# Projecting the x tiles in steps 4 to 22 of an adjacency scan in place of steps 4 to 30

### What is the reference?

```python
def reference(x, adj, W_q, b_q, W_k, b_k, W_v, b_v, ...):
    y = _layernorm(x)                     # (4096, 512)
    q, k, v = y @ W_q.T + b_q, y @ W_k.T + b_k, y @ W_v.T + b_v
    z = q @ k.T / sqrt(512) * adj         # about 4 ones in each row of adj
    z = where(z == 0.0, -10000.0, z)
    x = x + relu(softmax(z, axis=1) @ v)
    x = x + ffn(_layernorm(x))            # light FFN for all, heavy FFN for 512 routed tokens
    return x
```

### Which lines change?

The x tiles are spread over 19 steps in place of 27. The scatter of the first 16 records comes behind the last x tile in GpSimd's program, in place of three at a time between x tiles, and the low halves of the weights follow it. ScalarE makes the high halves of the weights in steps 26 and 28 in place of 10 and 11, and copies the queries of step s-2 ahead of the transposed tiles of step s.

```diff
 ADJ = 4
-FIRST_X, X_STEPS = 4, 27
+FIRST_X, X_STEPS = 4, 19
 X_STEP = [FIRST_X + t * X_STEPS // NT for t in range(NT)]
 STEPS = NT + 3
 RANK0_STEP = HALF + 1
-SCATTER0_STEP = X_STEP[HALF - 1] + 4
-PER_SCATTER = 3
 RECORDS0_STEP = NT - 2
...
                     low_rows(t)
-                    if t == 10:
-                        low_wv()
-                    if t == 12:
-                        low_light()
-                    n = PER_SCATTER * (X_STEP[t] - SCATTER0_STEP)
-                    if X_STEP[t] != X_STEP[t - 1] and 0 <= n < HALF:
-                        for m in range(n, min(HALF, n + PER_SCATTER)):
-                            scatter(m)
+                for m in range(HALF):
+                    scatter(m)
+                low_wv()
+                low_light()
                 pool.wait_ge(rank_out, 16 * HALF)
...
+                    for t in x_at(step - 2):
+                        leave_q(t)
                     for t in x_at(step):
                         leave_turned(t)
-                    if step == 10:
+                    if step == 26:
                         split_wv()
-                    if step == 11:
+                    if step == 28:
                         split_light()
-                    for t in x_at(step - 2):
-                        leave_q(t)
```

### Where does the old version spend its time?

One profiled execution on the slowest core, in us unless ns is written; L12 is line 12 of the kernel. 1 busy time (PEld: TensorE's weight loads), 2 busy tenths in 40 slices (PEclk: granted clock), 3 DMA queues, 4 the chain that ended last, 5 costly groups with the idle time before them and its releaser, 6 DMA issues. The chain is left out here.

```text
span 902.1 us, 10476 instructions
## 1 busy us (share of the span) xinstructions
PE 673.7 (75%) x3209; PEld 325.5 (36%) x3209; DVE 590.7 (65%) x1685; ACT 464.5 (51%) x707; POOL 448.9 (50%) x426
## 2 busy tenths in 40 slices
PE   5666666666950567789988899997399888685796
PEld 2423333332420223234434344443154444332342
DVE  4897875888974446688685988754234698666311
ACT  3768697966860224356564677675257700154100
POOL 2254466589517777777666675740100244344000
PEclk9868878978885688899999999998599998797898
DMA  9999999999938656699977787312478476530000
GB/s 339 398 398 397 328 333 395 410 387 411 387 135 244 196 178 178 178 290 320 227 238 260 247 287 241 103 66 82 163 277 292 160 267 203 194 105 0 1 24 23
DMA packets 82821, 211.22 MB, mean 234 GB/s; under 512 B 13124, under 2 KB 14148, under 8 KB 82760
## 3 DMA queue, kind: packets, MB, share of 16 engines
q1 hardware_dynamic: 59784, 139.60, 41.9%
q0 software_dynamic: 22976, 70.90, 25.9%
HBM read 166.85 MB, written 43.61 MB: 233 GB/s over the span
## 5 line engine op out<-in xcount | busy, mean ns | idle before, releaser
L864 POOL DMA_INDIRECT y_src<-qytab,idx x160 | 164.3, 1027 | 56.3 <-issue 46.3
L452 DVE FIND_INDEX8 raw<-ones,adj_sb 128x8 uint32<-128x1032 f32 x128 | 154.5, 1226 | 0.0
L903 PE MATMUL u_bank<-y_src,diag 128*128 128x512 f32 x320 | 146.2, 604 | 4.2 <-ACT diag L965 4.2
L1058 DVE CUSTOM_DVE_ANT_0 dot_junk<-own_src,y_src,rk 128x512 f32<-128x512 f32 x160 | 110.4, 749 | 54.4 <-DMA y_src<-qytab,idx 52.6
L564 ACT ACTIVATE counted_junk<-adj_sb 128x4096 f16<-128x4096 uint32 x32 | 115.9, 3622 | 14.6 <-DMA adj_sb<-in_adj 14.6
L921 PE MATMUL o_bank<-wv,mix_t 128*128 128x512 f16 x384 | 98.7, 412 | 29.3 <-DVE mix_t L1090 29.3
L687 PE MATMUL ps_q<-m_hl,y_t 128*128 128x512 f16 x384 | 104.0, 410 | 12.5 <-ACT q L581 6.6
L1613 POOL DMA_INDIRECT out<-res,tok x32 | 31.8, 995 | 105.1 <-DVE res L1677 102.3
L903 PEld LDWEIGHTS u_bank<-y_src,diag 128*128 128x128 f32 x320 | 59.4, 194 | 68.3 <-issue 67.8
L386 POOL TENSOR_SCALAR y<-xg,mv,rstd 128x512 f32<-128x512 f32 x32 | 66.7, 2085 | 32.2 <-DMA qytab<-y 31.6
L667 PE MATMUL ps_t<-ident,y_rows 128*128 128x128 f16 x256 | 23.9, 248 | 62.1 <-POOL y_rows L391 62.1
(11 more groups left out here) (340 smaller groups left out, 1235.7 us busy)
## 6 DMA issues: line engine op xcount, KB each, us to landing
adj_sb<-in_adj SPq DMA_DIRECT2D x32, 2048.0 KB, 12.1
xg<-in_x SPq DMA_DIRECT2D x8, 1024.0 KB, 13.0
qytab<-y SPq DMA_DIRECT2D x32, 256.0 KB, 10.9
qytab<-q SPq DMA_DIRECT2D x32, 256.0 KB, 10.4
x1tab<-x SPq DMA_DIRECT2D x32, 256.0 KB, 4.1
y2ttab<-y_t SPq DMA_DIRECT2D x32, 256.0 KB, 3.6
res<-y2ttab SPq DMA_DIRECT2D x8, 1024.0 KB, 5.9
res<-x1tab SPq DMA_DIRECT2D x8, 1024.0 KB, 6.1
```

Source lines behind the costliest of these rows:

```text
L452: last = dve.max_index(raw[:, t // GROUP % 2, t % GROUP, r * FIRST:(r + 1) * FIRST], ones8[:, :], adj_sb[:, t % ADJ, r, :])
L864: pool.indirect_dma_start(out=y_src[:, c % RING, :], out_offset=None, in_=qy_rows, in_offset=bass.IndirectOffsetOnAxis(ap=idx[:, u, n:n + ...
L903: pe.matmul(u_bank[b][:, :], diag[:, (CHUNK0[u] + n) % DIAGS, :], y_src[:, (CHUNK0[u] + n) % RING, :], start=(n == 0), stop=False, skip_gr ...
L1058: dve.tensor_tensor_reduce(out=dot_junk[:, c % JUNK], in0=own_src[:, u % QR, 0], in1=y_src[:, c % RING], scale=1.0, scalar=rk[:, TILES[u], ...
```

### What were the times without the change?

| what | before |
|---|---|
| time, median of 3 runs | 898.53 us (895.43 to 903.25) |
| profiled execution: time, span | 903.86 us, 902.1 us |
| mean granted TensorE clock | 0.874 |
| first copy of an x tile's high half on ScalarE starts | 44.97 us |
| 45 to 100 us: DMA, GB/s; granted clock | 375; 0.71 |
| 150 to 200 us: DMA, GB/s; granted clock | 395; 0.90 |
| 200 to 250 us: DMA, GB/s; granted clock | 400; 0.86 |
| busy from 45 to 250 us: TensorE, VectorE, ScalarE, GpSimd | 139.1, 169.4, 160.4, 129.6 us |
| projections ps_q (12 products a tile), whole span | 104.0 us in 384 |
| transposes ps_t (8 a tile), whole span | 23.9 us in 256 |
| search for ones on VectorE (4 a step), whole span | 154.5 us in 128 |
| VectorE's wait for x groups, 45 to 256 us | 19.5 us in 5 waits |

### Did it help?

The kernel now needs 4.7% more time.

The kernel with the change took 944.83 us, the median of six runs (942.84 to 947.32); the kernel before took 901.32 us in the six runs beside them. The ratio is 1.0472, with a 95% interval of 1.0442 to 1.0502: slower by 43.5 us. The profiled execution after has a span of 944.4 us, where that of before had 902.1 us.

A forecast was written before the change was run, and what follows sets the result against it. The prediction took the adjacency scan, about 45 to 269 us, to be bound by its DMA bytes. It summed +20 us of chain, less 8 gained, to about +11 us: 909 us, range 888 to 926.

The forecast's parts named there:

- likeliest case: Whole kernel: slower by over 1%, chance 0.50, against 0.33 for within 1% and 0.17 for faster by over 1%.
- The chain of the y stores: Adjacency scan, paired x tiles: GpSimd waits for a store four tiles back, delaying later work; net +20 us.
- the cost of the packed steps, +42 us: Adjacency scan: about six couples of consecutive paired steps, each 23 us where bytes alone need about 16, cost 42 us.
- about 16: Adjacency scan: the us in which the bytes alone would let two steps pass, against 23 us with the chain.
- The nine last steps, free of x, ... give back some 22: End of the adjacency scan: nine steps without x run at VectorE's 5 us in place of 7.5, returning some 22 us.
- the shorter tail: From the last scan's end to the next stage, 12.5 us: key choice needs about 8, so 4 us could go.
- The idle DMA shortens landings: Adjacency scan: DMA left idle by the chain lets transfers land sooner, offsetting part of the 42 us; no separate size given.
- The gains of 8 us: Adjacency scan and its tail: about 4 us from moving the weight splits plus 4 us from the tail.
- The 4 us for the splits: Scan stretch from 100 to 150 us: moving the weight splits out lifts 365 GB/s towards 398, about 4 us.
- The other side as forecast: Adjacency scan: four adjacency buffers hide the chain, bytes stay the limit, only 8 to 10 us gain remains: 889 us.

### Why was the prediction wrong?

The forecast was 909 us, 888 to 926; the change took 944.8. A loss was its likeliest case, but the loss came four times as large as it said.

**The main cause of the loss** is that two x tiles in a step leave less time between a transfer and the next use of its buffer than the transfer takes to land. Landings take 10.3 us for y, 10.6 for q and 12.6 for an x group, with four, four and two buffers. With six buffers for y and q and three for x, and nothing else changed, the changed kernel took 900.1 us, a ratio of 0.9983 (0.9957 to 1.0009) to the kernel before.

**The chain of the y stores.** The forecast named it: a store that has to land before GpSimd may normalise the tile four later, then low halves, transposes, products, ScalarE's copy. The trace shows this chain, and the runs show that it is enough: with only the y ring left at four buffers, and six for q and three for x, the kernel took 945.9 us, 46 more than with all three deeper. But it was only one of three. ScalarE also waited 45.6 us for q stores, where it had waited 1.7, and VectorE 62.7 us for x groups, where it had waited 19.5; the forecast priced neither. Left short alone, the q ring cost 31 us (931.0) and the x ring 25 (925.1). They stand behind each other: with the third x buffer and nothing else the kernel took 943.0 us, and only with all of it 900.1.

**The step that failed: the cost of the packed steps, +42 us, counted from "about 16" us for two steps by bytes alone.** About 8 us a step is the pace of the kernel before, whose steps carry fewer bytes. From ScalarE's first to its last copy of an x tile's high half there are 18 intervals after the change and 26 before. They took 252.5 - 43.2 = 209.3 us after and 252.2 - 45.0 = 207.2 before, which is 7.97 us each. So the packed steps cost 209.3 - 18 x 7.97 = 66 us more, and not 42.

- Bytes: with all rings deeper, at the pace of the bytes, the packed steps took 209.9 - 45.0 = 164.9 us, 9.16 us each. That is 18 x (9.16 - 7.97) = 21 us more than the old pace, for the bytes that had moved into them. The forecast put this at nothing.
- Waits: 209.3 - 164.9 = 44 us. That this lies so near the 42 is in part luck, as the 42 was counted from the old pace and from one ring of three.

**"The nine last steps, free of x, ... give back some 22"** came about as said, and was no gain. From the last high half to the next stage it took 59.8 us after and 16.6 before, while eight more steps lay there (one of the nine was free of x before, too). At the old pace these eight take 64 us, so they gave back 16.6 + 64 - 59.8 = 21 us, the shorter tail among it. That only pays for the 21 us of bytes in the packed steps: with the waits gone the kernel took 900.1 us, and stands beside the kernel before and not 20 us under it. The forecast's own sum was 42 - 22 - 8 = 12 us, which it gave as 11. Measured it is 66 - 21 = 45 us; the first high half came 1.8 us earlier, and the next stage began 43.5 us later.

**"The idle DMA shortens landings"** did not hold by anything that counts: y stores went from 10.9 to 10.3 us, q stores from 10.4 to 10.6.

There is a plain way to see the loss in the two traces. The last high half was made at 252.5 us after and at 252.2 before: in the same time, 32 x tiles were done with 19 steps of the adjacency in place of 27. The steps left over came on top. The last copy in the trace before, in that after, and in that with all rings deeper (start us, us, instruction):

```profile
252.21 0.67 ACT L570 ACTIVATE y_rows<-y 128x512 f16<-128x512 f32 x1
```

```profile
252.51 0.62 ACT L564 ACTIVATE y_rows<-y 128x512 f16<-128x512 f32 x1
```

```profile
209.94 0.62 ACT L581 ACTIVATE y_rows<-y 128x512 f16<-128x512 f32 x1
```

**The gains of 8 us.** The shorter tail came as forecast: 8.4 us from the last search to the next stage in place of 12.5. The 4 us for the splits did not show. With all rings deeper the stretch from 100 to 150 us moved 364 GB/s, as before the change (365). With 27 steps as before and only the splits moved and ScalarE's copies reordered, that stretch did rise, from 363 and 367 to 390 and 414 GB/s, but the kernel took 905.7 us, a ratio of 1.0043 (1.0019 to 1.0067): VectorE waited 11.5 us for the last x tile's products, where it had waited 3.9.

**The other side as forecast**, that the chain hides behind the four adjacency buffers and only gains remain, at 889 us, fell too: even without the waits the time is 900.1.

Why landings are long: the profile shows 256 KB stores landing in 10.3 us here, and stores of the same size (x1tab) in 4.4 us in the next stage, where the 2 MB adjacency loads are done. The Trainium skill, in "DMA: Bandwidth & Descriptors", section "Issuing engines are not separate DMA queues", says that all transfers run on the same 16 engines and interleave, whoever started them; these two landings agree with it, though no run held all else equal. By the Trainium skill's "SBUF — State Buffer", section "The DMA setup-cost knee", a transfer costs about 2 us plus its bytes at 436 GB/s, an estimate of 2.6 us for 256 KB; the 10.3 us measured here are four times that, and the measurement decides.

What stays open: with 27 steps, whether the moved splits or ScalarE's new order cost the 4 us; with 19 steps, how much of the wait for q stores the new order makes, which copies the queries, and so waits for their stores, ahead of the transposed tiles; and whether deeper rings would speed up the kernel before. None of these was run.

### What carries over to other kernels?

When work is packed into fewer steps, go through every ring of buffers and set the time from the issue of a transfer to the next use of its buffer against the landing time under load, loads and stores alike; the ring with the longest wait in a profile need not be the one that must grow. Here the x ring had the longest wait, 62.7 us, and growing it alone gave 2 us; growing two of the three gave nothing, 14 or 20 us, and growing all gave 45. A stage that is full of DMA gains nothing from moving bytes from late steps into early ones: what the late steps save is what the early ones now carry. A wait that disappears from one line and comes back behind another releaser has not been removed: with three x buffers, six for q and four for y, ScalarE's wait for q stores was gone, its wait for products was 68.8 us, and the kernel took 945.9 us.

### What was not expected of the hardware?

Landings hardly followed the load. The kernel after moved 311 GB/s from 45 to 256 us, where the kernel before moved 379, and yet y stores landed in 10.3 us in place of 10.9 and q stores in 10.6 in place of 10.4. The loads come in bursts when a count ends (an adjacency load at 232.76 us, two y stores from 233.35 and two q stores from 234.50), so a store may meet a full queue in a stage whose mean is not full; that reading was not tested by a run. With all rings deeper, at 383 GB/s, the stores from the first four buffers of each ring landed in 12.0 us.
